# A three-stage join in a one-core transformer kernel: first experts with projection, head output inside the second experts

## The edit

The first experts and the projection become one block, `early_stages`: the experts' preparation table runs on into the projection's first two tiles, x is saved tile by tile while the experts run, and the projection uses the experts' PSUM banks. In the projection the biased copy of Q and K on ScalarE goes; VectorE adds the bias itself while it takes the first third off, and the normalising of the rows goes from VectorE to ScalarE (with an offset made by GpSimd). The block for the output of the heads goes; its load, high part, low part, product and addition become steps of the second experts' preparation (units 2, 3, 7 and 8), two tiles ahead, and for the first two tiles they stand before the loop. Buffers shrink for room: `h_high` and `h_low` have 6 instead of 8. In the attention over the batch 7 steps stand before the loop and 3 behind it, where 3 and 1 stood.

```diff
-    FAR = dict(copy=9, turn=12, moments=12, aggregate=13, deviation=13, rows=15)
+    FAR = dict(copy=10, turn=12, moments=12, aggregate=13, deviation=13, rows=15)
+    OUTPUT = dict(o_high=2, o_low=3, o_project=7, o_add=8)
...
-    HOLD = 8
+    HOLD = 6
+H_SLOTS = (0, 1, 2, 3, 4, 5) + (0, 1, 2, 3, 4) * 2
...
+            elif self.OUTPUT.get(s) == u and not beyond(t, 2):
+                prepare(s, t + 2, parity)
+    def sync_heads(self, sync):
+        for t in range(TILES):
+            wait(sync, self.heads_loaded, t * 16)
+            wait(sync, self.o_low_done, t - 1)
+            sync.dma_start(self.heads_in[t % 2][:, :],
+                           column(self.heads, t)).then_inc(self.heads_loaded, 16)
+            wait(sync, self.x_loaded, t * 16)
+            sync.dma_start(column(self.k.xT, t), column(self.source, t)).then_inc(self.x_loaded, 16)
...
+            if s == "o_high":
+                nc.scalar.activation(self.o_high[parity][:, :], self.heads_in[parity][:, :],
+                                     ACT.Copy).then_inc(self.o_high_done, 1)
+            if s == "o_low":
+                nc.gpsimd.tensor_tensor(self.o_low[parity][:, :], self.heads_in[parity][:, :],
+                                        self.o_high[parity][:, :],
+                                        ALU.subtract).then_inc(self.o_low_done, 1)
+            if s == "o_project":
+                if not (isinstance(t, int) and t < 2):
+                    norm.wait_back(pe, t)
+                three_passes(nc, self.output_bank(t)[:, :], k.proj_part(3),
+                             (self.o_high[parity][:, :], self.o_low[parity][:, :])
+                             ).then_inc(self.o_projected, 1)
+            if s == "o_add":
+                nc.vector.scalar_tensor_tensor(column(k.xT, t), self.output_bank(t)[:, :],
+                                               k.biases[:, 3:4], column(k.xT, t), ALU.add,
+                                               ALU.add).then_inc(self.o_added, 1)
...
-def head_projection(nc, k, prefix):
+class Heads:
+        def tile(t, parity):
+            first(t, 0, parity)
+            if not beyond(t, 3):
+                copy_in(t + 3)
+            if not beyond(t, 1):
+                wait(act, self.v_done, t)
+                norm.cut_high(act, TILES + t + 1, 1 - parity, sh.route)
+            first(t, 1, parity)
+            if not beyond(t, 2):
+                norm.norm_rows_act(act, TILES + t + 2, parity, self.turned[parity])
...
+        def second(t, x, parity):
+            dve.wait_ge(self.first_done[x], t + 1)
+            wait(dve, self.third_done[x], t)
+            nc.vector.scalar_tensor_tensor(
+                self.rest[x][:, :], self.product[x][parity][:, :], k.biases[:, x:x + 1],
+                self.thirds[x][parity][:, 0, :], ALU.add,
+                ALU.subtract).then_inc(self.rest_done[x], 1)
+            dve.wait_ge(self.rest_done[x], t + 1)
+            nc.vector.tensor_copy(self.thirds[x][parity][:, 1, :],
+                                  self.rest[x][:, :]).then_inc(self.second_done[x], 1)
...
+        def tile(t, parity):
+            project(t, 0, parity)
+            if is_first(t):
+                for i in range(1, before.LAG):
+                    before.last_down(pe, i)
+            if not beyond(t, 1):
+                norm.turn_back(pe, TILES + t + 1, 1 - parity, sh.route)
+            project(t, 1, parity)
+            wait(pe, self.v_added, t)
+            for c in range(CH):
+                part = nc.tensor.matmul(self.v_bank[:, c * P:(c + 1) * P],
+                                        norm.full[parity][:, c * P:(c + 1) * P],
+                                        k.wv_full[:, 0:P], start=True, stop=True)
+            if not beyond(t, 3):
+                norm.turn(pe, TILES + t + 3, True, self.turned[1 - parity])
...
-            for r in range(3):
-                body(r, r)
-            with eng.Fori(1, STEPS // 3) as i:
-                for r in range(3):
-                    body(i * 3 + r, r)
-            body(STEPS - 1, 0)
+            for s in range(7):
+                body(s, s % 3)
+            with eng.Fori(2, STEPS // 3 - 1) as i:
+                for r in range(1, 4):
+                    body(i * 3 + r, r % 3)
+            for s in range(STEPS - 3, STEPS):
+                body(s, s % 3)
...
-        first_experts(nc, k, "moea_", ins["xT"])
-        head_projection(nc, k, "heads_in_")
+        early_stages(nc, k, "early_", ins["xT"])
         batch_attention(nc, k, "heads_")
-        head_output(nc, k, "heads_out_")
         late_stages(nc, k, "late_", out)
```

More of the change, by code:

```diff
@@ L155, in over_tiles, with over_tiles_far @@
     body(TILES - 1, 1)
+def over_tiles_far(eng, body):
+    body(0, 0)
+    body(1, 1)
+    with eng.Fori(1, TILES // 2 - 2) as i:
+        body(i * 2, 0)
+        body(i * 2 + 1, 1)
+    for t in range(TILES - 4, TILES):
+        body(t, t % 2)
 def is_last(t):
@@ L304, in turn @@
             self.wait_back(pe, t)
+        bank = self.bank if bank is None else bank
         for c in range(CH):
-            part = self.nc.tensor.transpose(self.bank[:, c * P:(c + 1) * P],
+            part = self.nc.tensor.transpose(bank[:, c * P:(c + 1) * P],
                                             self.xs[:, c * P:(c + 1) * P], self.k.ident[:, :])
@@ L664, in scalar @@
         steps = ("copy", "high", "exp", "w_copy", "share_copy", "rows")
-        for s, t in (("copy", 0), ("rows", 0), ("high", 0), ("copy", 1), ("exp", 0), ("rows", 1)):
+        if self.heads is not None:
+            steps += ("o_high",)
+            prepare("o_high", 0, 0)
+        prepare("copy", 0, 0)
+        if self.heads is not None:
+            prepare("o_high", 1, 1)
+        for s, t in (("rows", 0), ("high", 0), ("copy", 1), ("exp", 0), ("rows", 1)):
             prepare(s, t, t)
@@ L701, in gpsimd @@
         steps = ("low", "diagonals", "deviation")
-        for s, t in (("deviation", 0), ("low", 0), ("deviation", 1), ("diagonals", 0)):
+        if self.heads is not None:
+            steps += ("o_low",)
+            prepare("o_low", 0, 0)
+        prepare("deviation", 0, 0)
+        if self.heads is not None:
+            prepare("o_low", 1, 1)
+        for s, t in (("low", 0), ("deviation", 1), ("diagonals", 0)):
             prepare(s, t, t)
@@ L753, in vector @@
                  "moments", "aggregate")
-        for s, t in (("moments", 0), ("aggregate", 0), ("shift", 0), ("moments", 1),
+        if self.heads is not None:
+            steps += ("o_add",)
+            prepare("o_add", 0, 0)
+        for s in ("moments", "aggregate"):
+            prepare(s, 0, 0)
+        if self.heads is not None:
+            prepare("o_add", 1, 1)
+        for s, t in (("shift", 0), ("moments", 1),
                      ("aggregate", 1), ("total", 0), ("choose", 0), ("search", 0),
@@ L820, in tensor @@
         steps = ("back", "logits", "w_turn", "share", "turn")
-        for s, t in (("turn", 0), ("back", 0), ("logits", 0), ("turn", 1)):
+        if self.heads is not None:
+            steps += ("o_project",)
+            prepare("o_project", 0, 0)
+        prepare("turn", 0, 0)
+        if self.heads is not None:
+            prepare("o_project", 1, 1)
+        for s, t in (("back", 0), ("logits", 0), ("turn", 1)):
             prepare(s, t, t)
@@ L845, in tensor @@
         over_tiles(pe, tile)
[L848 to L878, removed]
 class Dense:
@@ L948, in prepare @@
         def prepare(s, T, t, parity):
-            sh.norm.deviation(pool, T)
+            sh.norm.deviation(pool, T, parity)
         def tile(t, parity):
@@ L1085, with __init__, sync, save @@
 STEPS = HEADS * PIECES
-def head_projection(nc, k, prefix):
+class Heads:
+    def __init__(self, nc, k, m, sh, before):
+        self.nc, self.k, self.sh, self.before = nc, k, sh, before
+        self.product, self.v_bank = (sh.gate, sh.up[0:2]), sh.up[2]
+        self.turned, self.rest = (sh.bank, sh.y), sh.gated[2:4]
+        self.thirds = [[m.sb(f"thirds{x}{i}", [P, 3, TILE], BF16) for i in range(2)] for x in "qk"]
+        self.v_done, self.v_added = m.sems("v_done v_added")
+        self.x_saved = m.sem("x_saved")
+        self.qk_done, self.first_done, self.rest_done, self.second_done, self.third_done = [
+            [m.sem(f"{name}_{x}") for x in "qk"] for name in
+            ("qk_done", "first_done", "rest_done", "second_done", "third_done")]
+        self.stored = [[m.sem(f"stored_{x}{i}") for i in range(2)] for x in "qk"]
+    def sync(self, sync):
+        k = self.k
+        def save(t):
+            sync.wait_ge(self.sh.y_added, t + 1)
+            wait(sync, self.x_saved, t * 16)
+            sync.dma_start(column(k.x_dram, t), column(k.xT, t)).then_inc(self.x_saved, 16)
+        def tile(t, parity):
+            for x in range(2):
+                wait_first(sync, self.third_done[x], t + 1)
+                for n in range(3):
+                    out = k.thirds_dram[x][n]
```

(142 more changed lines are left out.)

217 lines of the change are left out of this document (63 added, 154 removed).

## The computation

```python
x = x + 0.5 * experts(layernorm(x))          # 40 experts, top 6, 32 of them with silu(gate) * up @ Wd
x = x + attention(layernorm(x))              # Q, K, V with bias, 16 heads of 8, then heads @ Wo.T + bo
#   scores = einsum('bqhd,bkhd->hbqk', Q, K); softmax over axis 1, that is over the BATCH
x = x + 0.5 * experts(layernorm(x))          # the same experts again
x = x + 0.5 * dense(layernorm(x))
x = x + attention2(layernorm(x))
x = x + 0.5 * dense(layernorm(x))
```

## Baseline

| what | value |
|---|---|
| median of 3 runs | 3072.08 us (3069.92 to 3072.99) |
| time of the profiled execution | 3072.81 us |
| its span from first to last instruction | 3071.0 us, mean granted TensorE clock 0.972 |
| busy over the span | PE 2635.5 us (86%), DVE 2524.7 (82%), ACT 1876.2 (61%), POOL 2164.3 (70%) |
| first experts' last unit on PE | up to 644 us; last addition to `xT` on DVE at 648.38 |
| projection: first product of Q; last store issued | 664.39; 764.57 us |
| attention: first scores; last copy of the heads | 779.07; 1937.96 us |
| attention, 800 to 1000 us | DVE busy 199.38 of 200 us, POOL 185.27, PE 154.28 |
| output of the heads: first and last product | 1954.5; 1981.6 us |
| second experts: first gate product | 2005.46 us |

### Profiler output for the unedited kernel

One profiled execution on the slowest core, in us unless ns is written; L12 is line 12 of the kernel. 1 busy time (PEld: TensorE's weight loads), 2 busy tenths in 40 slices (PEclk: granted clock), 3 DMA queues, 4 the chain that ended last, 5 costly groups with the idle time before them and its releaser, 6 DMA issues. The chain is left out here.

```text
span 3071.0 us, 77897 instructions
## 1 busy us (share of the span) xinstructions
PE 2635.5 (86%) x25776; PEld 2026.8 (66%) x25776; DVE 2524.7 (82%) x4228; ACT 1876.2 (61%) x3247; POOL 2164.3 (70%) x1419
## 2 busy tenths in 40 slices
PE   5999999976677777777777777499999999999998
PEld 3777777754455555555555555277777777777776
DVE  5777777768899999999999999377777776777776
ACT  4666666645456666565666656266666666666665
POOL 3666666646799999999999999556666666751256
PEclk9999999988899999999999999789999999999999
DMA  3000000025111111111111111200000000000001
GB/s 115 1 1 0 0 0 0 1 86 133 41 36 36 33 33 32 31 35 31 31 32 33 31 31 28 112 1 1 0 0 0 0 0 1 0 1 1 0 18 38
DMA packets 85574, 77.02 MB, mean 25 GB/s; under 512 B 62832, under 2 KB 71408, under 8 KB 83952
## 3 DMA queue, kind: packets, MB, share of 16 engines
q1 hardware_dynamic: 83360, 71.35, 8.3%
q10 hardware_dynamic: 2128, 4.62, 0.4%
HBM read 50.76 MB, written 25.17 MB: 25 GB/s over the span
## 5 line engine op out<-in xcount | busy, mean ns | idle before, releaser
L1499 POOL TENSOR_TENSOR heads_e<-heads_e,heads_inverse 128x2048 f32<-128x2048 f32 x256 | 1049.1, 4104 | 96.0 <-ACT heads_inverse L1464 92.3
L1472 ACT ACTIVATE heads_e<-heads_score 128x1024 f32<-128x1024 f32 x512 | 511.2, 1024 | 385.2 <-PE heads_score L1369 371.4
L1423 DVE TENSOR_REDUCE heads_top<-heads_score 128x64 fp32r<-128x1024 f32 x512 | 601.9, 1220 | 11.4 <-PE heads_score L1359 11.4
L1430 DVE TENSOR_REDUCE heads_total<-heads_e 128x128 f32<-128x2048 f32 x256 | 583.9, 2281 | 0.0
L709 POOL TENSOR_TENSOR late_h_low<-late_h,late_h_high 128x512 fp32r<-128x512 f32 x256 | 330.2, 1290 | 210.9 <-ACT late_h_high L634 210.4
L1369 PE MATMUL heads_score<-heads_top,heads_minus 128*128 128x512 f32 x1024 | 365.4, 450 | 132.0 <-DVE heads_top L1423 126.1
L709 POOL TENSOR_TENSOR moea_h_low<-moea_h,moea_h_high 128x512 fp32r<-128x512 f32 x256 | 330.3, 1290 | 208.7 <-ACT moea_h_high L634 208.0
L1382 PE MATMUL heads_heads<-heads_e,heads_values 128*32 128x128 f32 x8192 | 290.9, 281 | 114.5 <-ACT heads_heads_out L1454 112.4
L1369 PEld LDWEIGHTS heads_score<-heads_top,heads_minus 128*128 128x128 f32 x1024 | 160.9, 191 | 284.2 <-DVE heads_top L1423 265.1
L1359 PEld LDWEIGHTS heads_score<-heads_queries,heads_keys 128*128 128x128 bf16 x8192 | 266.8, 100 | 112.7 <-issue 75.3
L1359 PE MATMUL heads_score<-heads_queries,heads_keys 128*128 128x64 bf16 x8192 | 304.9, 196 | 32.3 <-DMA heads_queries<-thirds_q 18.4
(11 more groups left out here) (269 smaller groups left out, 6067.8 us busy)
## 6 DMA issues: line engine op xcount, KB each, us to landing
heads_keys<-thirds_k SPq DMA_DIRECT2D x512, 32.0 KB
heads_queries<-thirds_q SPq DMA_DIRECT2D x512, 32.0 KB
thirds_q<-heads_in_thirdsq SPq DMA_DIRECT2D x48, 128.0 KB, 2.3
thirds_k<-heads_in_thirdsk SPq DMA_DIRECT2D x48, 128.0 KB, 2.3
xT<-in_xT SPq DMA_DIRECT2D x16, 256.0 KB, 2.7
x_kept<-xT SPq DMA_DIRECT2D x1, 4096.0 KB, 13.3
heads_kept<-heads_heads_out SPq DMA_DIRECT2D x256, 16.0 KB
heads_out_heads<-heads_kept SPq DMA_DIRECT2D x4, 1024.0 KB, 14.1
```

Of the source, the lines that this page charges most:

```text
L1423: nc.vector.tensor_reduce(top[half][:, :], score[slot][:, :].rearrange("p (b q) -> p q b", b=BATCH), AX.X, ALU.max).then_inc(top_done, 1)
L1430: nc.vector.tensor_reduce(total[slot % 2][:, :], e[slot][:, :, :, :].rearrange("p a q t -> p q a t"), AX.XY, ALU.add).then_inc(summed, 1)
L1472: nc.scalar.activation(e[c][:, :, half * HALF:(half + 1) * HALF, :], score[slot][:, :].rearrange("p (a t q) -> p a q t", a=BATCH // 2, t=2 ...
L1499: nc.gpsimd.tensor_tensor(e[piece][:, :, :, :], e[piece][:, :, :, :], inverse[piece % 2][:, :].unsqueeze(1).unsqueeze(3).broadcast_to([P, ...
```

## Forecast, written ahead of the run

It took gaps between blocks, VectorE's pace in projection and attention, and a full TensorE in the experts as the limits. The sum 3072 - 15 - 11 - 30 + 10 + 2 gave about 3028 us, range 3012 to 3043.

## On the chip

New time over old: 0.987, so faster.

The changed kernel takes 3034.4 us (median of 4 runs, 3030.5 to 3035.4) against 3072.2 us for the kernel before: a ratio of 0.987, 95% interval 0.9858 to 0.9882, or 37.8 us less. The profiled execution of the change spans 3033.6 us, that of before 3071.0, so the two traces hold 37.4 us of it.

| stretch | before, us | after, us | difference |
|---|---|---|---|
| start to the first tile's addition in the first experts | 91.80 | 95.33 | +3.5 |
| 13 more tiles of the first experts | 491.34 | 490.38 | -1.0 |
| from there to the projection's first product | 81.25 | 67.09 | -14.2 |
| projection, to its last store | 100.18 | 88.90 | -11.3 |
| to the attention's first scores | 14.50 | 16.02 | +1.5 |

What follows compares the result with a forecast made beforehand.

Steps and rivals of the forecast that it cites:

- First boundary: Between the first experts' last up product and the projection's first product: about 17 us hidden, 2 us normalising paid, gain 15 us.
- Projection: In the projection's 16 tiles, paced by VectorE: 5.5 instead of 6.3 us per tile, gain about 11 us (5 to 15).
- Moving four of the attention's 64 steps ahead of its loop and two behind it: In the attention over the batch: VectorE is busy 199.38 of 200 us and keeps its work, so worth about 0.
- Last boundary: Between attention and second experts: 60.4 us from first load to first gate product, about 10 and 20 stay, gain about 30.
- Second experts: In the second experts, TensorE full: three more passes in 14 tiles cost 10 us, other engines' added steps 2 us.
- The allowance of 2 us: In the second experts: added ScalarE, GpSimd and VectorE steps should fit in those engines' idle time; 2 us allowed.
- The strongest way to slower: Second experts' added steps on TensorE's path cost 47 us, projection loses 6, boundaries give 45: about 3080 us; slower's chance 0.03.

## Looking back

### Why the prediction was right, and where its steps missed

The forecast was 3028 us, faster, within 3012 to 3043; measured were 3034.4 against 3072.2. The main cause is the one forecast: TensorE no longer stands idle at two borders between blocks (14.2 and 30.2 us less) and the projection is shorter (11.3 us less), while 13 tiles of the second experts pay 19.5 us of it back. Joining experts and projection (with steps moved out of the attention's loop) and nothing else gave 3048.7 us, and joining the heads' output with the second experts brings that to 3034.4. But the gain stands only with these steps moved: with the old loop, and all else as in the change, the kernel took 3087.8 us, slower than before.

- **First boundary, forecast 15 us less: 14.2.** From the experts' last up product to the first product of Q it went from 20.6 to 4.9 us, and the experts' stretch ahead of it, which now holds two more tiles of normalising, took 1.6 us more (2 were forecast).
- **Projection, forecast 11 us less: 11.3, by a wrong account.** 100.2 us became 88.9. The reasoning was that VectorE, which sets the pace, loses 1.36 of 6.3 us per tile and takes about 0.2 us more for two subtractions. That gives 5.1 us; 5.5 was put down, and 16 tiles at 5.5 are 12 us less, not 11. Measured were 5.42 us. In fact VectorE's cast of K grew from 0.43 to 1.10 us, because GpSimd's subtraction for Q now runs at the same time. With that subtraction held back until the cast is done, the cast took 0.43 us and the stage 83.9 us. So the sum's term came out right by luck: an estimate that was too cautious met a cost that was not seen.
- **Moving four of the attention's 64 steps ahead of its loop and two behind it, forecast worth 0: this step fails.** As a term of the sum it holds (1158.9 us before, 1157.1 after), and that is all that VectorE's 199.38 busy us of 200 could say. It said nothing of what the old loop would do behind other code. There the attention took 1204.8 us, and nine of its steps were 23 instead of 17.8 us long. Each was the first in a round of three: TensorE's branch back to the beginning of the loop took 4.7 to 5.1 us instead of 0.21, two packets of instructions came during it and seven more in the round, and in the later rounds without a long branch there were none. So the stand is the loading of instructions. The move is worth 53 us by the medians (3087.8 and 3034.4), more than the whole gain. Which property of the code ahead has the loop's code loaded again was not tried. The Trainium skill, "Runtime: NRT & Kernel Launch", section "Instruction fetch mechanics", says: "A taken branch whose target isn't in the current 2-page window forces a DMA fetch of the target page before execution can continue". The trace agrees in that packets of instructions come during each of the nine long branches; why the ten others that jump back need none, no run here shows.
- **Last boundary, forecast 30 us less: 30.2, and 2.5 more in the tile behind it.** From the last copy of the heads to the first gate product it went from 57.4 to 27.2 us. One reading was wrong: the gate product taken as the first (2005.46 us) was the third, the first was at 1995.34, so the old stretch was 10 us shorter than stated. What stays was overrated by as much: load, product and routing up to the gate take 19.8 us from the first load, not 30. Two errors of one size cancelled, which is luck. The 2.5 us go with the granted clock: it was at its lower level (0.50, that is 1.2 GHz) in the 15 us from the first gate product before, and at 0.86 on average in the 13 us from it after.
- **Second experts, forecast 12 us more in 14 tiles: 19.5 in 13, the term that was mis-sized.** A tile went from 37.76 to 39.26 us, 1.50 more. The three passes of the heads' product account for about 0.70. The rest is TensorE waiting for the routing weights, 0.85 us per tile. The allowance of 2 us for VectorE's, ScalarE's and GpSimd's added steps went by their mean idle time, but VectorE's addition of the heads' output, 0.75 us, stands in unit 8 of a tile's 16, in the middle of the chain that makes the weights (units 5 to 10), and TensorE asks for them in unit 11. With the addition cut from 512 to 8 columns the wait fell from 11.0 to 4.4 us in 13 tiles. With TensorE asking one unit later it vanished: 38.17 us per tile and 3019.2 us in all, 0.9812 of the kernel before, with an interval (0.9795 to 0.9828) that lies below the change's (0.9858 to 0.9882). A part of that is not the output's: the first experts, which share the table, gained about 0.2 us per tile as well.
- **Not foreseen, 5 us more:** the first experts' first tile ends 3.5 us later. Its products follow one another at 0.43 us between 43 and 57 us, where before most of those from 42.5 to 50 came at 0.24; the granted clock reads 1.00 from 43 to 50 us in both traces, so it does not tell why. Two kernels that are the same up to there (the one with the short addition and the one with the subtraction held back) ended this tile at 93.0 us instead of 95.3, the others at 95.1 to 95.6. The cause was not tried. The start of the attention is 1.5 us longer.

The strongest way to slower, with all added steps on TensorE's path (3.4 us per tile), did not come about: 1.50 us per tile did.

### What to carry to other kernels

When code ahead of a loop changes, look at the loop again, even if nothing in it has been touched: compare the lengths of its rounds, the times of its branch and the packets of the instruction queue, for a stall there shows on the engine as a wait for no semaphore. Work that fits an engine's mean idle time can still be too late: place it outside the chain that another engine asks for next, or let that engine ask later. Check each term of a sum by itself in the trace after, since right totals hid three wrong steps here.

### What the runs showed of the hardware

- A loop of TensorE whose code had not changed gained stands of 4.0 to 4.5 us in 8 (in one kernel) and 9 (in another) of its 20 rounds when the code ahead of it changed, and lost them when four of its steps were moved out of it ahead and two behind. The branch back to the loop's beginning took 4.6 to 5.1 us there instead of 0.21, and each such round moved nine instruction packets where the other rounds behind the first moved none. In the kernel before, the loop ran from 885 to 1910 us without one. With the stands the times also scattered, 3083 to 3103 us against 3030 to 3035 without.
- VectorE's cast of 128x512 from float32 to bfloat16 in SBUF took 0.43 us alone and 1.03 to 1.22 us (once 0.82) when GpSimd's subtraction of the same size had begun before it; it ended 0.28 us after the subtraction in all 14 tiles where the two met. The timeline of the change shows it (start us, us):

```profile
664.34 1.16 POOL L1227 TENSOR_TENSOR early_heads_thirdsq<-early_gated,early_heads_thirdsq 128x512 bf16<-128x512 f32 x1
...
664.75 1.03 DVE L1256 CAST early_heads_thirdsk<-early_gated 128x512 bf16<-128x512 f32 x1
```

  The subtraction ends at 665.50 us, the cast at 665.78. The Trainium skill, "SBUF — State Buffer", section "Who interferes with whom", has it that VectorE and GpSimd share a pair of ports, which a cast can take in its fast mode, and that the one that begins second waits for the whole instruction of the other. The trace agrees in that the cast ends only when the subtraction has, and so does the run in which the subtraction was held back, where the cast took 0.43 us.
